# Graph attention on one core: the scores of a pair of octets computed in two halves, one ahead of the second octet's turn

## The chip, the core and the metric

The kernel runs on one NeuronCore of a Trainium2 chip. Its five engines are TensorE (matrix products, PE in the profile, with its weight loads as PEld), VectorE (DVE), ScalarE (ACT), GpSimd (POOL) and SyncE (SP); each runs its own queue of instructions in order, and they meet at semaphores. The metric is the device time of one execution in microseconds. The kernel before takes 4463.1 us (median of three runs, 4452.94 to 4477.56).

## What is computed

12500 nodes with 64 features, 400000 edges sorted by their destination. For each node up to 32 neighbours are gathered and pass through a masked self-attention, a pooling attention with one learned seed, and a small decoder; the result is added to the node's features and normalised.

```python
h = x @ w_lin + b_lin
dense = zeros((n, 32, 64)).at[edge_dst, pos].set(h[edge_src], mode='drop')
xb = _mab(dense, dense, enc..., mask)          # q k^T, softmax, times v; feed-forward
xp = relu(xb @ pma_lin_w + pma_lin_b)
p  = _mab(seed, xp, pma..., mask)              # one query per node
dd = _mab(p, p, dec...)
x  = layernorm(x + relu(nan_to_num(dd)))
```

where the scores of `_mab` are `einsum('bqd,bkd->bqk', q, k) / sqrt(d)`: for each node a 32 x 32 matrix in the first attention.

## The kernel before

**Tiling.** 32 neighbours of one node fill 32 partitions, so a tile of 128 partitions holds four nodes; eight such tiles are an octet (32 nodes), and there are 391 octets. A pair of tiles side by side, turned, has its features on 128 partitions (64 for each tile), so an octet is four such pairs (`PAIRS`) in 512 columns.

**Steps.** All engines walk the same software pipeline: step t works on octet t in its first stage, and on earlier ones in the later stages (`L_SCORES = 1`, `L_SOFTMAX = 2`, `L_NORM = 3`, `L_ATTEND = L_FF = L_PMA = 4`, `L_BACK = 5`, up to `L_Y = 15`). The order inside a step is written out by hand for each engine, in a function `step(s)`. 16 steps are written out at the start, then a loop of 16 steps a body runs (line 400, `steps`), then the rest. `has(lag)` holds in each step, `has_batch(lag)` in every second, `has_iteration(lag)` in every fourth. `s.octet(lag)`, `s.batch(lag)` and `s.iteration(lag)` are counts for the waits: how many octets, pairs or groups of four lie before.

**Storage.** `gathered` has 8 buffers of an octet, `qT` 4 and `hT` 8 slots of 512 columns. PSUM has 8 banks: `B_Q` for turned queries, `B_HX` for turned inputs and for `xp` turned back, `B_S` and `B_S + 1` for the scores of a pair of octets, `B_AV`, `B_FF`, `B_POOL`, `B_SEED`. The scores have no second buffer: VectorE must have read those of the last pair (its multiplication L1112 into `probs`, semaphore `p_norm`) before new ones are written.

**TensorE's step, in order.** L678 attention times values (waits for `p_diag` and `h2_sb`); in some steps matmuls of the decoder (L782, L780) and L693; L702 turns `xp` back and L710 takes the pooling's scores; L717 feed-forward (waits for VectorE's `h`, semaphore `h2_sb`); every fourth step L724, the pooling (waits for `y_ok`, set by VectorE's L1237); L666 the turn of octet t's queries and inputs, two groups of four transposes (waits for the gather to land); L751 the second product (waits for VectorE's `xb`); and in odd steps the scores: four small matmuls of the counts in every second of these (L761, L762) and 64 products at L769, which the profile shows as 128 matmuls and 128 weight loads. A product takes 64 rows and 32 columns of the array; it needs `qT` and `hT` of octet t-1 or t, which ScalarE copies from PSUM after the turn (L836 and the `hT` copy, semaphores `q_sb` and `h_sb`).

**The others.** VectorE: `h` (L1064), the mask and sums of the softmax (L1087 to L1112), `xb` (L1125), the maximum and difference (L1132, L1136), the transposes into `probs_diag` (L1215), `rows` (L1237), the pooling (L1184, L1190), and every fourth step a search of the edge list (L971 to L991). ScalarE: copies and exponentials (L791, L832, L836, L844). GpSimd: eight gathers a step (L574), which wait for `av_ps`, the end of L678 of the octet that had the buffer. SyncE: rows of the edge list.

Three helpers stand in the rows as lines of their own: `wait` (L122), `wait_apart` (L131), which also counts the wait in `pe_passed`, and `fin_op` (L780, L782).

Of the kernel before, what the change touches and what calls it, by code (L numbers as in the profile page):

```python
# [32 lines left out]
P = 128  # L33
D = 64
DEG = 32
QUADS = P // DEG
OCT = 8
PAIRS = OCT // 2
OCTS_PER_IT = P // (QUADS * OCT)
RING = 8  # L40
# [14 lines left out]
L_SCORES = 1  # L55
# [62 lines left out]
def wait(eng, sem, count):  # L118

    if isinstance(count, int) and count <= 0:  # L120
        return
    eng.wait_ge(sem, count)  # L122


def wait_apart(eng, sem, count, passed):

    if isinstance(count, int) and count <= 0:
        return
    eng.wait_ge(sem, count)
    if not isinstance(count, int):  # L130
        eng.sem_inc(passed, 1)  # L131


def gnn_kernel(nc, a, out):
# [17 lines left out]
    def tiles_of(octet):  # L152
        if not isinstance(octet, int):
            return OCT
        return min(max(-(-N // QUADS) - octet * OCT, 0), OCT)
# [11 lines left out]
    with ExitStack() as ctx:  # L167
        def sb(name, shape, dt=F32):
            return ctx.enter_context(nc.sbuf_tensor(name, shape, dt))

        def sem(name):
            return ctx.enter_context(nc.semaphore(name))
# [7 lines left out]
        qT = sb("qT", [P, 4, 512])  # L180
        hT = sb("hT", [P, RING, 512])
# [98 lines left out]
        ps = ctx.enter_context(nc.psum_tensor("ps", [P, 8, 512], F32))  # L280
        B_Q, B_HX, B_S, B_AV, B_FF, B_POOL, B_SEED = 0, 1, 2, 4, 5, 6, 7
# [55 lines left out]
        q_sb = sem("q_sb")  # L337
        h_ps = sem("h_ps")
        h_sb = sem("h_sb")
        s_ps = sem("s_ps")  # L340
# [17 lines left out]
        p_norm = sem("p_norm")  # L358
# [32 lines left out]
        pe_passed, pool_passed, dve_passed = sem("pe_passed"), sem("pool_passed"), sem("dve_passed")  # L391
# [192 lines left out]
        def _(pe):  # L584
# [18 lines left out]
            for lo in range(0, SAMPLES, 512):  # L603
                hi = min(lo + 512, SAMPLES)
# [16 lines left out]
            for c in range(CHUNKS):  # L621
# [9 lines left out]
                for k in range((min((c + 1) * CHUNK, ITS) - c * CHUNK) // 2):  # L631
                    for h in range(2):
                        mm = pe.matmul(ps[:, 4 + c % 2 - 2 * h, k * ROW:(k + 1) * ROW],
                                       turned[D * h:D * h + D, c % 2, k * P:(k + 1) * P],
                                       wtab[D * h:D * h + D, :], start=True, stop=True)
# [26 lines left out]
            def turn(s, c, bank):  # L662

                for p in range(PAIRS):
                    lo = 2 * p * ROW + c
                    mm = pe.transpose(ps[:, bank, p * P:(p + 1) * P],  # L666
                                      gathered[:, s.slot(0, RING), lo:lo + 2 * ROW - 2:3], ident[:, :])
                return mm

            def step(s):  # L670
                if s.has(L_ATTEND):
# [3 lines left out]
                    for p in range(PAIRS):  # L675
                        for h in range(2):
                            lo = (2 * p + h) * ROW + 2
                            mm = pe.matmul(ps[D * h:D * h + D, B_AV, p * P:(p + 1) * P],  # L678
                                           gathered[:, s.slot(L_ATTEND, RING), lo:lo + ROW - 2:3],
                                           probs_diag[:, s.slot(L_ATTEND, 4) // 2,  # L680
                                                      OCT * h + PAIRS * s.slot(L_ATTEND, 2) + p, :],
                                           start=True, stop=True)
# [11 lines left out]
                if s.has(L_BACK):  # L694
# [6 lines left out]
                    for p in range(PAIRS):  # L701
                        mm = pe.transpose(ps[:, B_HX, p * P:(p + 1) * P],  # L702
                                          xp[:, s.slot(L_BACK, 2), p * P:(p + 1) * P], ident[:, :])
# [5 lines left out]
                    for p in range(PAIRS):  # L709
                        mm = pe.matmul(ps_seed[DEG * c:DEG * c + DEG, :], seed_u[:, 6 - 2 * p:38 - 2 * p],  # L710
                                       xp[:, s.slot(L_BACK, 2), p * P:(p + 1) * P],
                                       start=(p == 0), stop=(p == PAIRS - 1))
# [6 lines left out]
                if s.has_iteration(L_POOL):  # L719
# [3 lines left out]
                    for c in range(OCTS_PER_IT):  # L723
                        mm = pe.matmul(ps[DEG * c:DEG * c + DEG, B_POOL, :],  # L724
                                       weights2[:, c].rearrange("p t a -> p (t a)"),
                                       xp_rows[:, (s.slot(L_POOL, RING) + c) % RING, :], start=True, stop=True)
# [5 lines left out]
                if s.has_iteration(L_OUT):  # L732
                    if s.has_iteration(L_WEIGHTS):
                        wait(pe, weights2_ok, s.iteration(L_WEIGHTS) + 1)
                    fin_op(s, L_OUT, decr_ok, ps_fin[:, 0:D], decr, ident)
                if s.has(0):

                    wait(pe, q_sb, s.octet(0))
                    landed = tiles_of(s.octet(0))
                    if landed:  # L740
                        pe.wait_ge(g_in[s.slot(0, RING)], s.round(0) * (16 * OCT) + 16 * landed)
                    turn(s, 0, B_Q).then_inc(q_ps, 1)

                    if s.has(L_BACK):
                        wait(pe, back_sb, s.octet(L_BACK - 1))
                    else:
                        wait(pe, h_sb, s.octet(0))
                    turn(s, 1, B_HX).then_inc(h_ps, 1)
# [2 lines left out]
                    pe.matmul(ps[:, B_FF, :], pma_diag[:, :], xb[:, s.slot(L_PMA, 2), :], start=True, stop=True  # L751
                              ).then_inc(pma_ps, 1)
                if s.has_batch(L_SCORES):
                    wait(pe, p_norm, s.batch(L_SCORES))
                    wait(pe, q_sb, s.octet(L_SCORES - 2))
                    wait_apart(pe, h_sb, s.octet(L_SCORES - 2), pe_passed)
                    if s.has_iteration(L_SCORES):
                        m = s.iteration(L_SCORES)
                        wait_apart(pe, count_ok, m + 1, pe_passed)
                        par = s.slot(L_SCORES, RING) // OCTS_PER_IT  # L760
                        pe.matmul(ps_counts[:, 0:QUADS], fold, count_quad[:, par, :], start=True, stop=True)  # L761
                        pe.matmul(ps_counts[:, QUADS:QUADS + 1], pool_perm, count[:, par, :], start=True, stop=True)  # L762
                    for par in range(2):
                        for p in range(PAIRS):
                            for q in range(QUADS):
                                for h in range(2):
                                    lo = p * P + DEG * q
                                    hi = D * h
                                    mm = pe.matmul(  # L769
                                        ps[DEG * q:DEG * q + DEG, B_S + h,  # L770
                                           (PAIRS * par + p) * DEG:(PAIRS * par + p + 1) * DEG],
                                        qT[hi:hi + D, s.slot(L_SCORES - par, 4), lo:lo + DEG],
                                        hT[hi:hi + D, s.slot(L_SCORES - par, RING), lo:lo + DEG],
                                        start=True, stop=True)
                    mm.then_inc(s_ps, 1)
            def fin_op(s, lag, ready, out_, lhs, rhs):

                wait_apart(pe, ready, s.iteration(lag) + 1, pe_passed)
                if rhs is ident:
                    mm = pe.transpose(out_, lhs[:, :], rhs[0:lhs.shape[0], 0:lhs.shape[0]])  # L780
                else:
                    mm = pe.matmul(out_, lhs[:, :], rhs[:, :], start=True, stop=True)  # L782
                mm.then_inc(fin_ps, 1)

            steps(pe, step)


# [513 lines left out]
```

## Time and profile before

| | |
|---|---|
| median of three runs | 4463.1 us |
| the profiled execution | 4480.94 us |
| its span, first to last instruction | 4479.1 us |
| instructions | 129856 |
| mean granted TensorE clock | 0.871 |

The profile shows that one execution. Its page gives each engine's busy time, the queues of the DMAs, the chain of waits and the costliest groups; the trace behind it gives the single instructions. In a row of a group stand busy time and mean duration of one, then the idle time of the engine ahead of these instructions and what ended it; "issue" stands where no semaphore was found. Matmuls are pipelined and overlap each other, so their single durations add up to more than the time they take together; busy time is their union.

### The profile page before, as it was taken

What the parts mean: (1) busy time and instruction counts of PE and PEld (TensorE: products, weight loads), DVE (VectorE), ACT (ScalarE), POOL (GpSimd) and SP (SyncE); (2) the same over time, 40 slices, a digit from 0 to 9 for tenths busy, and PEclk for the clock granted to TensorE, in tenths of its full rate; (3) what the DMA queues carried; (4) which work ended last, traced back from release to release, by engine and by line L of the source; (5) the groups of instructions that cost most, each with busy time, mean ns of one, the idle gap of its engine ahead of it and who ended that gap; (6) DMA issues with size and microseconds to landing.
All of it is one profiled execution on the core that took longest, in us unless ns stands there. A gap on an engine that the chain in (4) does not pass through costs nothing.

```text
span 4479.1 us, 129856 instructions
## 1 busy us (share of the span) xinstructions
PE 3265.9 (73%) x43268; PEld 2069.9 (46%) x43268; DVE 3066.2 (68%) x7134; ACT 1163.8 (26%) x2208; POOL 3014.6 (67%) x3189
## 2 busy tenths in 40 slices
PE   4777776767777777777777676777776767777777
PEld 3444444545444444444444454544444544444444
DVE  4676676767667767676667676766676767667775
ACT  2222222222222222222222222222222222222322
POOL 3777766767667667676666676766666767667771
PEclk7888888889888988888889888888898888888988
DMA  5333332323233323232333232332333333323330
GB/s 193 87 90 88 88 80 78 83 77 84 79 80 84 80 78 83 79 82 78 80 80 81 78 83 79 80 80 78 83 80 80 82 80 82 79 78 87 82 100 16
DMA packets 179221, 371.68 MB, mean 83 GB/s; under 512 B 61453, under 2 KB 114357, under 8 KB 178501
## 3 DMA queue, kind: packets, MB, share of 16 engines
q0 software_dynamic: 154272, 325.79, 27.5%
q1 hardware_dynamic: 23909, 36.73, 2.6%
q8 instruction: 387, 6.34, 0.6%
q14 instruction: 333, 2.73, 0.2%
q10 hardware_dynamic: 320, 0.10, 0.0%
HBM read 349.58 MB, written 16.32 MB: 82 GB/s over the span
## 4 chain that ended last, share of the span: by engine, by line
PE 52%; issue 21%; DVE 18%; POOL 4%; ACT 4%; DVEq 1%; ACTq 0%; DMA 0%; SPq 0%; POOLq 0%
PE ps L717 10%; PE ps L710 7%; PE ps L769 7%; PE ps L666 6%; PE ps L678 5%; DVE windows L988 5%; PE ps L751 4%; PE ps L724 4%; POOL gathered L574 4%; PE ps L702 4%; DVE xb L1125 3%; PE ps L782 3%; DVE top L1132 3%; DVE h L1064 2%; DVE ps L1136 2%
## 5 line engine op out<-in xcount | busy, mean ns | idle before, releaser
L574 POOL DMA_INDIRECT gathered<-node_table,idx x3125 | 2961.4, 948 | 1295.1 <-issue 904.1
L1064 DVE SCALAR_TENSOR_TENSOR h<-ps,cols,hT 128x512 f32<-128x512 f32 x391 | 293.2, 750 | 736.2 <-PE ps L678 726.6
L717 PE MATMUL ps<-h,ff_diag 128*128 128x512 f32 x782 | 469.4, 684 | 244.1 <-DVE h L1064 244.0
L836 ACT ACTIVATE qT<-ps,cols 128x512 f32<-128x512 f32 x391 | 267.6, 685 | 1382.0 <-PE ps L666 1369.8
L678 PE MATMUL ps<-probs_diag,gathered 128*64 128x128 f32 x6256 | 487.3, 299 | 123.4 <-issue 120.6
L666 PE MATMUL ps<-ident,gathered 128*128 128x128 f32 x3128 | 535.5, 324 | 46.6 <-DMA gathered<-node_table,idx 46.6
L1215 DVE STREAM_TRANSPOSE probs_diag<-probs 32x512 f32<-32x512 f32 x784 | 549.0, 700 | 18.4
L666 PEld LDWEIGHTS ps<-ident,gathered 128*128 128x128 f32 x3128 | 445.1, 204 | 249.8 <-issue 243.4
L678 PEld LDWEIGHTS ps<-probs_diag,gathered 128*64 128x64 f32 x6256 | 393.3, 172 | 289.0 <-issue 278.1
L724 PE MATMUL ps<-xp_rows,weights 128*32 128x512 f32 x784 | 187.6, 1044 | 404.2 <-issue 403.7
L710 PE MATMUL ps<-xp,seed_u 128*32 128x128 f32 x3128 | 442.0, 288 | 0.0
L751 PE MATMUL ps<-xb,pma_diag 128*128 128x512 f32 x782 | 431.7, 636 | 2.8 <-DVE xb L1125 2.8
L791 ACT ACTIVATE xp_rows<-ps 128x512 f32<-128x512 f32 x391 | 233.4, 597 | 704.1 <-PE ps L702 695.9
L1125 DVE SCALAR_TENSOR_TENSOR xb<-ps,cols,h 128x512 f32<-128x512 f32 x391 | 292.3, 748 | 181.1 <-PE ps L717 180.5
L769 PE MATMUL ps<-hT,qT 64*32 64x32 f32 x25088 | 333.9, 203 | 56.2 <-issue 36.7
L702 PE MATMUL ps<-ident,xp 128*128 128x128 f32 x1564 | 264.9, 296 | 142.7 <-ACT xp L844 128.4
L769 PEld LDWEIGHTS ps<-hT,qT 64*32 64x32 f32 x25088 | 278.4, 107 | 185.3 <-issue 175.9
L710 PEld LDWEIGHTS ps<-xp,seed_u 128*32 128x32 f32 x3128 | 325.1, 115 | 79.7 <-issue 72.5
L832 ACT ACTIVATE ps<-ps 128x512 f32<-128x512 f32 x196 | 114.1, 582 | 741.6 <-DVE ps L1136 741.6
L844 ACT ACTIVATE xp<-ps,cols 128x512 f32<-128x512 f32 x391 | 271.1, 693 | 83.7 <-PE ps L751 69.9
L988 DVE COPY_PREDICATED windows<-below_bits,windows 128x128 int32<-128x128 int32 (+8 forms) x882 | 214.1, 243 | 105.9 <-DVE windows L988 11.6
L717 PEld LDWEIGHTS ps<-h,ff_diag 128*128 128x128 f32 x782 | 124.1, 200 | 330.5 <-issue 329.3
(197 smaller groups left out, 3324.3 us busy)
## 6 DMA issues: line engine op xcount, KB each, us to landing
windows<-win_table SPq DMA_DIRECT2D x6016, 2.8 KB
gathered<-node_table,idx POOLq DMA_INDIRECT x3125
node_table<-gathered SPq DMA_DIRECT2D x24, 384.0 KB, 2.9
out_rows<-rows SPq DMA_DIRECT2D x5, 416.0 KB
win_table<-in_dst SPq DMA_DIRECT2D x1, 1716.0 KB
win_table<-in_src SPq DMA_DIRECT2D x1, 1716.0 KB
rows<-in_x SPq DMA_DIRECT2D x2, 640.0 KB, 5.2
rows<-in_x SPq DMA_DIRECT2D x1, 768.0 KB, 7.2
```

The source lines that it names most:

```text
L574: pool.indirect_dma_start(out=gathered[:, s.slot(0, RING), t * ROW:(t + 1) * ROW], out_offset=None, in_=table, in_offset=bass.IndirectOffs ...
L666: mm = pe.transpose(ps[:, bank, p * P:(p + 1) * P], gathered[:, s.slot(0, RING), lo:lo + 2 * ROW - 2:3], ident[:, :])
L678: mm = pe.matmul(ps[D * h:D * h + D, B_AV, p * P:(p + 1) * P], gathered[:, s.slot(L_ATTEND, RING), lo:lo + ROW - 2:3], probs_diag[:, s.slo ...
L702: mm = pe.transpose(ps[:, B_HX, p * P:(p + 1) * P], xp[:, s.slot(L_BACK, 2), p * P:(p + 1) * P], ident[:, :])
L710: mm = pe.matmul(ps_seed[DEG * c:DEG * c + DEG, :], seed_u[:, 6 - 2 * p:38 - 2 * p], xp[:, s.slot(L_BACK, 2), p * P:(p + 1) * P], start=(p ...
L717: pe.matmul(ps[:, B_FF, :], ff_diag[:, :], h2[:, s.slot(L_FF, 2), :], start=True, stop=True).then_inc(ff_ps, 1)
L751: pe.matmul(ps[:, B_FF, :], pma_diag[:, :], xb[:, s.slot(L_PMA, 2), :], start=True, stop=True).then_inc(pma_ps, 1)
L769: mm = pe.matmul(ps[DEG * q:DEG * q + DEG, B_S + h, (PAIRS * par + p) * DEG:(PAIRS * par + p + 1) * DEG], qT[hi:hi + D, s.slot(L_SCORES - ...
L988: V.copy_predicated(src_win[:, 0:far], below_bits[:, b:b + 1].broadcast_to((P, far)), src_win[:, 1 << b:(1 << b) + far]).then_inc(shifted, 1)
L1064: V.scalar_tensor_tensor(h2[:, s.slot(L_H2, 2), :], ps[:, B_AV, :], c_("bo1", P), hT[:, s.slot(L_H2, RING), :], ALU.add, ALU.add).then_inc ...
L1125: V.scalar_tensor_tensor(xb[:, s.slot(L_FF, 2), :], ps[:, B_FF, :], c_("ff_b", P), h2[:, s.slot(L_FF, 2), :], ALU.add, ALU.max).then_inc(x ...
L1215: V.transpose(probs_diag[lo:lo + DEG, s.slot(L_NORM, 4) // 2, :, lo:lo + DEG], pr[lo:lo + DEG, :].rearrange("p (t j) -> p t j", j=DEG)).th ...
```

## The change

The scores' loop becomes a function `scores_of(s, par)`, one half of 32 products. The half of octet t-1 (par 0) is issued ahead of the turn of octet t, behind the pooling and the decoder's matmuls; the half of octet t (par 1) stays at the end of the step, behind L751 and the matmuls of the counts. The wait for `p_norm` goes with the first half. The first half has waits of its own for `q_sb` and `h_sb`, for the copies of octet t-1. `s_ps`, for which the softmax waits, is set behind the second half as before.

The numbering of the halves: in `qT` slot `L_SCORES - par` holds octet t-1 for par = 0 and octet t for par = 1.

```diff
+                if s.has_batch(L_SCORES):
+                    wait(pe, p_norm, s.batch(L_SCORES))
+                    wait(pe, q_sb, s.octet(L_SCORES - 1))
+                    wait_apart(pe, h_sb, s.octet(L_SCORES - 1), pe_passed)
+                    scores_of(s, 0)
                 if s.has(0):
 
                     wait(pe, q_sb, s.octet(0))
@@ -751,7 +756,6 @@
                 if s.has_batch(L_SCORES):
-                    wait(pe, p_norm, s.batch(L_SCORES))
                     wait(pe, q_sb, s.octet(L_SCORES - 2))
                     wait_apart(pe, h_sb, s.octet(L_SCORES - 2), pe_passed)
                     if s.has_iteration(L_SCORES):
...
-                    for par in range(2):
-                        for p in range(PAIRS):
-                            for q in range(QUADS):
-                                for h in range(2):
...
-                    mm.then_inc(s_ps, 1)
+                    scores_of(s, 1).then_inc(s_ps, 1)
+
+            def scores_of(s, par):
+
+                for p in range(PAIRS):
+                    for q in range(QUADS):
+                        for h in range(2):
+                            lo = p * P + DEG * q
+                            hi = D * h
+                            mm = pe.matmul(
+                                ps[DEG * q:DEG * q + DEG, B_S + h,
+                                   (PAIRS * par + p) * DEG:(PAIRS * par + p + 1) * DEG],
+                                qT[hi:hi + D, s.slot(L_SCORES - par, 4), lo:lo + DEG],
+                                hT[hi:hi + D, s.slot(L_SCORES - par, RING), lo:lo + DEG],
+                                start=True, stop=True)
+                return mm
```

## Rows read from the trace of the kernel before

**Rows 1.** The page, busy time of each engine (share of the span, instructions).

```profile
PE 3265.9 (73%) x43268; PEld 2069.9 (46%) x43268; DVE 3066.2 (68%) x7134; ACT 1163.8 (26%) x2208; POOL 3014.6 (67%) x3189
```

**Rows 2.** The page, chain that ended last, shares of the span by engine.

```profile
PE 52%; issue 21%; DVE 18%; POOL 4%; ACT 4%; DVEq 1%; ACTq 0%; DMA 0%; SPq 0%; POOLq 0%
```

**Rows 3.** Timeline of step 3 (modulo 4): start us, duration us, instruction, [idle before <- releaser].

```profile
2065.66 0.75 DVE L1064 SCALAR_TENSOR_TENSOR h<-ps,cols,hT 128x512 f32<-128x512 f32 x1
...
2066.56 2.05 PE L717 MATMUL ps<-h,ff_diag 128*128 128x512 f32 x2 [2.63 <-DVE h L1064]
...
2072.24 0.28 DVE L1237 SCALAR_TENSOR_TENSOR rows<-ps,nonempty,rows 128x64 f32 x1
...
2072.62 1.93 PE L724 MATMUL ps<-xp_rows,weights 128*32 128x512 f32 x8 [4.02 <-issue]
...
2074.49 1.98 PE L666 MATMUL ps<-ident,gathered 128*128 128x128 f32 x8
...
2077.35 1.29 PE L769 MATMUL ps<-hT,qT 64*32 64x32 f32 x128
2077.45 0.69 ACT L844 ACTIVATE xp<-ps,cols 128x512 f32<-128x512 f32 x1 [0.35 <-PE ps L751]
...
2079.76 0.75 DVE L1064 SCALAR_TENSOR_TENSOR h<-ps,cols,hT 128x512 f32<-128x512 f32 x1 [3.26 <-PE ps L678]
```

**Rows 4.** The page, a DMA queue and groups: busy us, mean ns, idle before, releaser.

```profile
q8 instruction: 387, 6.34, 0.6%
...
L574 POOL DMA_INDIRECT gathered<-node_table,idx x3125 | 2961.4, 948 | 1295.1 <-issue 904.1
...
L666 PE MATMUL ps<-ident,gathered 128*128 128x128 f32 x3128 | 535.5, 324 | 46.6 <-DMA gathered<-node_table,idx 46.6
...
L769 PE MATMUL ps<-hT,qT 64*32 64x32 f32 x25088 | 333.9, 203 | 56.2 <-issue 36.7
```

**Rows 5.** Windows over bursts of L769: length, PE, PEld busy, granted clock, DMA.

```profile
2077.34:2078.63 1.29, 1.28 (x128) 1.18 (x128) 1.00 0.37 84
...
2135.21:2137.85 2.64, 1.70 (x128) 1.38 (x128) 1.00 0.35 92
...
2179.77:2181.80 2.03, 1.85 (x128) 1.54 (x128) 1.00 0.39 106
2205.64:2207.07 1.43, 1.42 (x128) 1.31 (x128) 0.79 0.28 78
sum 14.63, PE 13.00 PEld 11.01; mean PE 1.62 PEld 1.38
```

**Rows 6.** Timeline, weight loads of three other bursts of L769.

```profile
2026.60 0.63 PEld L769 LDWEIGHTS ps<-hT,qT 64*32 64x32 f32 x62 [0.76 <-issue]
...
2118.38 1.01 PEld L769 LDWEIGHTS ps<-hT,qT 64*32 64x32 f32 x101 [0.76 <-issue]
2119.58 0.29 PEld L769 LDWEIGHTS ps<-hT,qT 64*32 64x32 f32 x20 [0.19 <-issue]
...
2137.58 0.16 PEld L769 LDWEIGHTS ps<-hT,qT 64*32 64x32 f32 x9 [1.04 <-issue]
```

**Rows 7.** Timeline of step 1 (modulo 4), around the turn.

```profile
2089.90 0.69 DVE L1112 TENSOR_TENSOR probs<-ps,share 128x512 f32<-128x512 f32 x1
...
2090.52 1.00 PEld L666 LDWEIGHTS ps<-ident,gathered 128*128 128x128 f32 x8 [0.17 <-issue]
2090.52 1.19 PE L666 MATMUL ps<-ident,gathered 128*128 128x128 f32 x8
...
2091.88 0.59 ACT L791 ACTIVATE hT<-ps 128x512 f32<-128x512 f32 x1
...
2092.81 0.36 PE L761 MATMUL ps<-count_quad,consts 128*128 128x4 f32 x2 [0.24 <-issue]
```

**Rows 8.** Timeline of step 1 one cycle earlier.

```profile
2047.21 0.69 DVE L1112 TENSOR_TENSOR probs<-ps,share 128x512 f32<-128x512 f32 x1
...
2047.94 1.19 PE L666 MATMUL ps<-ident,gathered 128*128 128x128 f32 x8
```

More of the change, by code:

```diff
@@ L762, in step @@
                         pe.matmul(ps_counts[:, QUADS:QUADS + 1], pool_perm, count[:, par, :], start=True, stop=True)
-                    for par in range(2):
-                        for p in range(PAIRS):
-                            for q in range(QUADS):
-                                for h in range(2):
[L767 to L774, printed above, removed]
-                    mm.then_inc(s_ps, 1)
+                    scores_of(s, 1).then_inc(s_ps, 1)
[12 more added lines that the diff above has]
+                return mm
             def fin_op(s, lag, ready, out_, lhs, rhs):
```

## The prediction, made before the changed kernel was run

> **What bounds the kernel now.** I call a step by its number modulo 4, since the one-in-four work (pooling, search, decoder) repeats in that rhythm; scores are computed in the odd steps. The page first [rows 1]: TensorE is busy 73% of the span, VectorE 68%, GpSimd 67%. None is full, so the limit is a chain that passes between engines, and the chain of waits names TensorE (52%) and VectorE (18%) [rows 2]. The timeline shows the hand-over. In step 2 VectorE runs the search behind its own work, so `h` of step 3 starts only at 2065.66 and ends at 2066.41; TensorE has idled 2.63 us for it in front of L717. Behind it VectorE does its share of the softmax, `xb`, four transposes and `rows` (L1237, ends 2072.52), and the pooling L724 starts at 2072.62 with 4.02 us of idle ahead of it: that is the wait for `y_ok`, although the row says "issue". From there TensorE goes on without a gap: pooling, turn (L666), L751, 128 score instructions in 1.29 us, then L678 of step 0, for which VectorE waits 3.26 us ahead of its next `h` [rows 3]. So what TensorE takes for scores at the end of steps 1 and 3 is on the path. GpSimd issues 3125 gathers of 948 ns, with 904.1 us of "issue" between 2959 of them, some 3,900 us in all [rows 4]: about 500 us below the span.
>
> **What a score burst costs.** 25088 score instructions in 196 bursts: busy 333.9 us, idle ahead of them 56.2 [rows 4], 390.1 together or 1.99 us a burst. An unbroken burst takes 1.29 us [rows 3]; 196 of them would take 252.8. So 137 us are lost inside bursts. The table of one loop body's eight bursts (2050 to 2207) gives 14.63 us against 8 x 1.29 = 10.32; it shows 1.29, 2.03 and 2.64 us for the same 128 instructions at full clock [rows 5]. TensorE waits for no data there, all inputs were there before the first matmul. The weight loads tell where the stream breaks: after 101 loads in 1.01 us, 0.19 us of nothing, then 20 more; in another, 1.04 us of nothing before the last 9 [rows 6]. With their matmuls some 200 instructions went out in 1 us. I read the breaks as instructions used faster than they are brought: queue 8, kind instruction, moves 387 packets, 6.34 MB, 16 KB each [rows 4]. A half burst of 64 would be over before load 101. One burst broke after 62 loads [rows 6], so this is no sharp limit.
>
> **The change, part by part.**
> 1. Half of each burst, 64 of 128 instructions, 0.65 of 1.29 us, goes ahead of the turn. Same work, same engine. Does it fill idle time? In step 3 the 4.02 us lie ahead of the pooling and the half is put behind it: no. In step 1 the turn has no idle ahead of it [rows 7]: no. Only the 13 waits for a gather, 46.6 us ahead of L666 [rows 4], could cover it: 13 x 0.65 = 8 us at most; I count zero, since a gather that is late sets the pace of the next ones too.
> 2. The breaks. Between the halves now lie the turn (1.19 us [rows 7]) and L751, about 2 us with some 24 instructions, in which others can be brought. If all the loss goes, 137 us are gained; if none, 0. The breaks at 101 and later are cured if the supply catches up in between, the one at 62 is not. I take about 70%: 95 us.
> 3. The wait for `p_norm` moves ahead of the turn. Queued behind it on TensorE are the turn, L751 and the rest of the step; ScalarE's copies wait for the turn. In step 3 VectorE finishes `p_norm` well before L1237, for which TensorE waits anyway: free. In step 1 it ends at 2089.90 + 0.69 = 2090.59, the turn has begun at 2090.52 [rows 7]; one cycle before, 2047.90 against 2047.94 [rows 8]. From the end of what is waited for to the first matmul it takes 0.15 us (`h` ends 2066.41, L717 starts 2066.56 [rows 3]) or, with two waits and a count in the queue, 0.34 (`hT` ends 2092.47, L761 starts 2092.81 [rows 7]). So each step 1 stops for 0.1 to 0.4 us, 0.25 by the middle: 98 x 0.25 = 25 us, between 10 and 39. The added waits for `q_sb` and `h_sb` are for copies a step old; in step 1 their instructions are in the 0.34, in step 3 they pass while TensorE works off the pooling.
> 4. One more switch between 64x32 tiles and the full array in each odd step. No row shows its price. Nearest: weight loads idle 0.17 us where the shape changes ahead of the turn, with no idle of the matmuls [rows 7]. Bounds 0 and 0.17 us, 0 to 33 us in 196 steps; the matmul row is the nearer, but the first matmul of tiles has nothing to overlap with, so 0.08: 15 us.
> 5. What gets late. The turn, both copies and `xp` come 0.65 us later, the end of the step does not, and the distance from the turn to the rest of the scores stays. `xp` ends at 2078.14, 0.79 us after the first score matmul (2077.35) [rows 3]; step 0 needs it behind L678. With half a burst there are 0.65 us plus the 1.1 us from the burst's end (2078.64) to `h` (2079.76), so 1.0 us of cover is left. GpSimd's wait for `av_ps` keeps its place.
> 6. The clock. After the idle of step 3 it is low (L724 1.93 us; the turn 1.98 us [rows 3] against 1.19 [rows 7]: 1.2 against 2.4 GHz). The half burst now lies in that stretch and the turn moves towards the full clock. A burst at a mean granted clock of 0.79 took 1.43 us instead of 1.29 [rows 5], so scores suffer less than a turn does: up to 0.2 us gained in each step 3, 20 us. If instead the full clock came back one turn later, 0.79 us lost, 77 us in 98 steps. I take 0 and keep both.
>
> Sum: -95 + 25 + 15 = -55 us. The profiled execution took 4480.94 us (span 4479.1), so 4426, 0.9877 of it; of the median of the runs shown, 4463.1, that is 4408 us.
>
> **Two rules that speak against it.** Rows 5 and 6 show 128 equal instructions in 1.29 to 2.64 us, and rows 4 packets of 16 KB. The Trainium skill, "Runtime: NRT & Kernel Launch", section Instruction fetch mechanics, says that blocks of 16 KiB are fetched ahead and that this is hidden because dispatch is slower than the fill. The trace agrees with the block, not with the hiding. By that rule part 2 would be 0 and the time that of rival A. Rows 7 show no idle of the matmuls at a change of shape. The Trainium skill, "TensorEngine Tiling (Array Packing)", section Key Properties, says that a change of tiling mode drains TensorE. By that rule part 4 would be at its upper bound, and the sum -37 us.
>
> **Rivals.**
> A, slower: the breaks are not relieved. If the supply catches up too slowly, the second half breaks where the burst did. For it: bursts of step 1 break although the microseconds ahead of them use few instructions. Against it: the breaks come after 1 us of running, not at the start. Price: parts 3 and 4 alone, +40 us: 4521, on the median 4503. It decides from the point where under 40 of the 137 us come back.
> B, no change: about 60 us relieved, and part 3 at 39 us or the clock back later in some steps: -20 to +20 us, 4443 to 4483.
> C, more: all 137 us go, the costs are 10 and 0, and the low clock falls on scores (20): -147, 4317.
> D, the change does not do what it says: the first half starts no sooner than the turn did, as its input arrives only then. In step 1 that is so; it has no time of its own, it is in part 3.
>
> **How the numbers follow.** Forecast 0.60, at 4408, its own range 4370 to 4438 (relief of about 65 to 133 us at these costs). A 0.14, B 0.20, C 0.06. The range for 8 in 10 leaves out A's price and C's: 4360 to 4480. Half a per cent, 22 us, is about what a measurement of this kernel can tell from no change. Faster by more: 0.57 of the forecast, C, and B's edge 0.01, together 0.64. Within: 0.03 of the forecast, 0.19 of B, 0.01 of A, 0.23. Slower: the rest of A, 0.13.
>
> **What would show it.** Busy plus idle of the score lines falls from 390 us to about 295, and half bursts of 0.65 us stand unbroken in the timeline: part 2. Breaks of 0.2 us in second halves: rival A. Idle of 0.1 to 0.4 us ahead of the first half in step 1, released by L1112: part 3. Idle of the matmuls at each switch: part 4. The duration of the turn in step 3, 1.98 or nearer to 1.19: part 6. The 391 steps are 24.4 loop bodies of 16, so a body should lose 55/24.4 = 2.3 us. The forecast is wrong if the breaks follow the place in the program and not the length of a burst.

## The result, and the profile after

The changed kernel takes 4319.0 us (median of nine runs, 4297.1 to 4333.9) against 4464.2 (ten runs): ratio 0.9666, 95% interval 0.9643 to 0.9689. The profiled execution took 4326.6 us, its span 4324.8, 154.3 below that of before. All ratios here leave out one execution, of the kernel before shifted by 64 places (experiment 1), that took 10609 us at a granted clock of 0.275. The lines of the changed kernel are 4 to 8 numbers higher behind the edit: L776 is the score line (L769 before), L756 the second product (L751), L1072 `h` (L1064), L1120 the multiplication that gives `p_norm` (L1112), L790 the decoder (L782).

The page after, answering to [rows 1, 2, 4]: busy time of each engine, the chain's shares by engine, and groups (busy us, mean ns, idle before, releaser).

```profile
PE 3184.4 (74%) x43268; PEld 2023.1 (47%) x43268; DVE 3063.0 (71%) x7134; ACT 1159.7 (27%) x2208; POOL 3014.9 (70%) x3189
...
PE 48%; DVE 23%; issue 21%; POOL 3%; ACT 2%; DVEq 1%; ACTq 0%; DMA 0%; SPq 0%; POOLq 0%
...
L666 PE MATMUL ps<-ident,gathered 128*128 128x128 f32 x3128 | 507.1, 311 | 53.9 <-DMA gathered<-node_table,idx 53.7
L678 PE MATMUL ps<-probs_diag,gathered 128*64 128x128 f32 x6256 | 462.3, 291 | 108.6 <-issue 103.6
...
L776 PE MATMUL ps<-hT,qT 64*32 64x32 f32 x25088 | 355.9, 211 | 12.8 <-DVE probs L1120 3.9
L702 PE MATMUL ps<-ident,xp 128*128 128x128 f32 x1564 | 252.9, 286 | 125.2 <-ACT xp L852 125.2
```

Two of these groups on the page of before, which the rows ahead of the prediction leave out:

```profile
L678 PE MATMUL ps<-probs_diag,gathered 128*64 128x128 f32 x6256 | 487.3, 299 | 123.4 <-issue 120.6
...
L702 PE MATMUL ps<-ident,xp 128*128 128x128 f32 x1564 | 264.9, 296 | 142.7 <-ACT xp L844 128.4
```

Here is the surprise. TensorE does the same 43268 matmuls in 81.5 us less busy time. The score line gives only 21 us of the 154 (390.1 to 368.7, busy and idle together). Lines that the change does not touch give more: L678 40 us (610.7 to 570.9), L702 29.5 (407.6 to 378.1), L666 21. VectorE's and GpSimd's busy times are within 3.2 us of those before.

Cut into steps (steps 0 to 15 of a body, mean of 21 loop bodies, from one start of L678 to the next, in us; the middle column is experiment 2 below):

```
steps of the body      before   whole burst, waits in front   after
1 and 2                18.16    18.30                         16.61
9 and 10               20.28    18.79                         16.81
11 and 12              25.82    26.62                         24.24
the ten others        114.64   115.02                        114.88
body                  178.91   178.73                        172.54
```

Six steps of sixteen give the whole gain, 6.6 us a body; the other ten give nothing. Of the 6.6 us, 4.1 lie in steps 2, 10 and 12, which compute no scores at all (1.06, 2.03 and 1.02). So I looked at steps 9 and 10 first. Timeline of TensorE in the kernel before, one body in which TensorE stops for long in the middle of the burst (start, duration, instruction, [idle before]), and windows over it (length, busy of PE, PEld, DVE, ACT, POOL, granted clock, DMA share, GB/s):

```profile
882.51 1.63 PE L769 MATMUL ps<-hT,qT 64*32 64x32 f32 x118
885.94 0.34 PE L769 MATMUL ps<-hT,qT 64*32 64x32 f32 x10 [1.80 <-issue]
886.21 1.97 PE L678 MATMUL ps<-probs_diag,gathered 128*64 128x128 f32 x16
...
889.98 1.92 PE L710 MATMUL ps<-xp,seed_u 128*32 128x128 f32 x8
```

```profile
882.00:886.00 4.00, 2.13 (x128) 1.88 (x132) 1.83 (x5) 0.74 (x2) 2.92 (x4) 0.91 0.33 83
886.00:890.50 4.50, 4.50 (x36) 3.37 (x36) 1.98 (x5) 0.41 (x1) 3.44 (x4) 0.50 0.32 87
```

The same place in the changed kernel:

```profile
857.66 1.04 PE L776 MATMUL ps<-hT,qT 64*32 64x32 f32 x64
858.63 1.17 PE L666 MATMUL ps<-ident,gathered 128*128 128x128 f32 x8
859.64 1.02 PE L756 MATMUL ps<-xb,pma_diag 128*128 128x512 f32 x2
...
861.41 1.00 PE L776 MATMUL ps<-hT,qT 64*32 64x32 f32 x64
862.34 1.13 PE L678 MATMUL ps<-probs_diag,gathered 128*64 128x128 f32 x16
```

Before, 118 score matmuls, then 1.80 us with nothing, then the last 10. Behind it the granted clock is 0.50, which is 1.2 GHz: L678 takes 1.97 us instead of 1.13, L710 1.92 instead of 1.06. After, no such stop and no low clock behind it. This stop costs twice: once itself and once in the step that follows. The kernel before shows it without any edit, since in 2 of its 21 bodies the long stop of step 9 is missing. Step 10 of such a body, and of one with the stop:

```profile
1423.37:1429.70 6.33, 6.33 (x46) 4.06 (x45) 4.86 (x12) 0.60 (x1) 4.80 (x6) 1.00 0.33 87
1598.98:1608.25 9.27, 9.27 (x51) 5.88 (x45) 4.95 (x12) 0.60 (x1) 6.86 (x8) 0.65 0.32 86
```

In the two bodies without the stop, step 10 takes 6.33 us at a granted clock of 1.00, as after the change (6.34); in the 19 others it takes 7.7 to 9.3 us at 0.65 to 0.79. The stops in steps 2 and 12 seldom do this: the mean clock of these steps is 0.98 and 0.99.

Where such stops lie, in the kernels of this study without the pooling's move: I numbered TensorE's instructions from the loop's jump, those of its queue included, and listed the places where more than 0.65 us pass inside L678 or the scores, or ahead of L702 behind the decoder's matmul, in more than two of 21 bodies.

```
kernel                           place: bodies of 21, mean us
before                           471: 15, 1.04;  2263: 19, 1.76;  2775: 16, 1.13
before, shifted by 64            407: 12, 1.53;   919: 21, 1.89;  2711: 11, 2.15
before, shifted by 128          1367: 20, 1.46;  3159: 12, 1.45
before, shifted by 192            23: 19, 1.88;  1303:  6, 1.85;  1815: 13, 1.90
whole burst, waits in front      466: 15, 0.95;  2258: 10, 1.97;  2770: 17, 1.58
split in steps 1 alone          2770: 19, 1.56
split in steps 3 alone           466: 15, 0.88;  2258: 18, 1.97
after                            none
after, shifted by 128            none
after, shifted by 192             18: 21, 2.25
half behind the turn             none
half ahead of the pooling        none
```

All places of the kernel before are 215 modulo 256, and queue 8, kind instruction, moves packets of 16384 bytes (6.34 MB in 387 [rows 4]). If a packet is such a block of 256, an instruction has 64 bytes (an estimate from the two numbers). The stops are at the edges between the blocks.

The packets of queue 8 say what the stops wait for. In each of the 50 long stops of the kernel before, TensorE goes on 1.13 to 1.48 us after the end of a packet (median 1.3), and the packet itself takes about 1 us. The same holds for all long stops of the eight kernels in the table that have any, 287 with a few that lie up to five places beside the one named: 1.13 to 1.63 us. At the same three edges of the changed kernel, where nothing stops, the packet has landed 1.4 to 3.0 us before TensorE gets there. From a packet's start to the first instruction behind the edge it is at least 2.1 us in these stops, and an unbroken burst of 256 instructions takes 1.29.

### The profile page after: what moved, and what is told of

Read it like the earlier page. It is cut to its first block, busy times and chain, and to the rows that moved or that the text cites. A ratio compares the mean times of both kernels' runs of the same rounds, so it can differ in the third digit from the quotient of the medians.

```text
span 4324.8 us, 130219 instructions
## 1 busy us (share of the span) xinstructions
PE 3184.4 (74%) x43268; PEld 2023.1 (47%) x43268; DVE 3063.0 (71%) x7134; ACT 1159.7 (27%) x2208; POOL 3014.9 (70%) x3189
## 3 DMA queue, kind: packets, MB, share of 16 engines
q8 instruction: 387, 6.34, 0.6%
## 4 chain that ended last, share of the span: by engine, by line
PE 48%; DVE 23%; issue 21%; POOL 3%; ACT 2%; DVEq 1%; ACTq 0%; DMA 0%; SPq 0%; POOLq 0%
PE ps L717 9%; PE ps L776 7%; PE ps L710 6%; PE ps L666 6%; PE ps L678 5%; DVE windows L996 5%; PE ps L724 4%; PE ps L756 4%; POOL gathered L574 3%; DVE xb L1133 3%; PE ps L702 3%; DVE top L1140 3%; PE ps L790 2%; DVE h L1072 2%; DVE flags L950 2%
## 5 line engine op out<-in xcount | busy, mean ns | idle before, releaser
L574 POOL DMA_INDIRECT gathered<-node_table,idx x3125 | 2961.7, 948 | 1141.4 <-issue 912.4
L1072 DVE SCALAR_TENSOR_TENSOR h<-ps,cols,hT 128x512 f32<-128x512 f32 x391 | 293.2, 750 | 633.3 <-PE ps L678 628.2
L717 PE MATMUL ps<-h,ff_diag 128*128 128x512 f32 x782 | 471.6, 687 | 242.9 <-DVE h L1072 242.9
L666 PE MATMUL ps<-ident,gathered 128*128 128x128 f32 x3128 | 507.1, 311 | 53.9 <-DMA gathered<-node_table,idx 53.7
L678 PE MATMUL ps<-probs_diag,gathered 128*64 128x128 f32 x6256 | 462.3, 291 | 108.6 <-issue 103.6
L678 PEld LDWEIGHTS ps<-probs_diag,gathered 128*64 128x64 f32 x6256 | 377.6, 169 | 271.0 <-issue 257.6
L724 PE MATMUL ps<-xp_rows,weights 128*32 128x512 f32 x784 | 186.8, 1040 | 405.3 <-issue 404.9
L666 PEld LDWEIGHTS ps<-ident,gathered 128*128 128x128 f32 x3128 | 427.8, 201 | 91.6 <-issue 75.3
L776 PEld LDWEIGHTS ps<-hT,qT 64*32 64x32 f32 x25088 | 298.0, 115 | 294.9 <-issue 267.4
L710 PE MATMUL ps<-xp,seed_u 128*32 128x128 f32 x3128 | 427.2, 281 | 0.0
L756 PE MATMUL ps<-xb,pma_diag 128*128 128x512 f32 x782 | 417.4, 617 | 1.8 <-DVE xb L1133 1.8
L776 PE MATMUL ps<-hT,qT 64*32 64x32 f32 x25088 | 355.9, 211 | 12.8 <-DVE probs L1120 3.9
L710 PEld LDWEIGHTS ps<-xp,seed_u 128*32 128x32 f32 x3128 | 316.5, 112 | 72.2 <-issue 69.0
L702 PE MATMUL ps<-ident,xp 128*128 128x128 f32 x1564 | 252.9, 286 | 125.2 <-ACT xp L852 125.2
L717 PEld LDWEIGHTS ps<-h,ff_diag 128*128 128x128 f32 x782 | 124.6, 200 | 327.2 <-issue 325.9
```

Source lines behind the costliest of these rows:

```text
L574: pool.indirect_dma_start(out=gathered[:, s.slot(0, RING), t * ROW:(t + 1) * ROW], out_offset=None, in_=table, in_offset=bass.IndirectOffs ...
L666: mm = pe.transpose(ps[:, bank, p * P:(p + 1) * P], gathered[:, s.slot(0, RING), lo:lo + 2 * ROW - 2:3], ident[:, :])
L702: mm = pe.transpose(ps[:, B_HX, p * P:(p + 1) * P], xp[:, s.slot(L_BACK, 2), p * P:(p + 1) * P], ident[:, :])
L717: pe.matmul(ps[:, B_FF, :], ff_diag[:, :], h2[:, s.slot(L_FF, 2), :], start=True, stop=True).then_inc(ff_ps, 1)
L776: mm = pe.matmul(ps[DEG * q:DEG * q + DEG, B_S + h, (PAIRS * par + p) * DEG:(PAIRS * par + p + 1) * DEG], qT[hi:hi + D, s.slot(L_SCORES - ...
L1072: V.scalar_tensor_tensor(h2[:, s.slot(L_H2, 2), :], ps[:, B_AV, :], c_("bo1", P), hT[:, s.slot(L_H2, RING), :], ALU.add, ALU.add).then_inc ...
```

## The experiments

Theory (length): blocks of 256 instructions are brought one ahead; a whole score burst uses up 256 instructions in 1.3 us, and where the edges lie so that most of a block is burst, the next has not come. Halves with the turn and L751 in between never use a block that fast. Rival (place): the change shifted the program by a few instructions and the stops went by luck. Second rival: the gain is the scores' new place, work moved into idle time or into the low clock.

**1. The kernel before, shifted.** The edit, with n = 64, 128 and 192:

```diff
         def _(pe):
+            for _pad in range(n):
+                pe.sem_inc(pe_passed, 1)
             pe.wait_ge(w_first, 16 * len(FIRST_LOADS))
```

> The kernel before with 64 semaphore increments put ahead of TensorE's first wait, so all its later instructions lie 64 places further in the program; they hide in the wait for the first weights or cost a few us. The trace of before shows three long stops of TensorE at fixed places of the loop body (mean 0.89, 1.59 and 0.97 us), 256 or a multiple of 256 instructions apart; the changed kernel has none. Theory length: whatever the shift, some of the eight unbroken runs of 256 score instructions swallow a whole block before the next has come, so 2 or 3 long stops a body remain, at other places: 4410 to 4520 us. Theory place: the change only shifted the program, and the stops go or come with the place; then one of the three shifts should give about 4330 us with whole bursts.

> As the shift by 64, by 128 places. Theory length: 2 or 3 long stops a body, 4410 to 4520 us. Theory place: a time near 4330 us at one of the shifts, with no long stop.

> As the shift by 64, by 192 places. Theory length: 2 or 3 long stops a body, 4410 to 4520 us. Theory place: a time near 4330 us at one of the shifts, with no long stop.

All their lines behind the edit are 2 numbers higher. Measured: 4466.2 us (ratio 0.9998, 0.9975 to 1.0021), 4489.2 (1.005, 1.0019 to 1.0081) and 4510.1 (1.0093, 1.0054 to 1.0132). The increments themselves cost more than I had said: TensorE's first matmul starts at 10.7, 20.5 and 30.3 us instead of 5.1. The loop body is free of that: 178.3, 178.8 and 179.3 us, against 178.9 unshifted. The grid of possible stops moved by exactly 64, 128 and 192 places (215, 151, 87 and 23 modulo 256), and the edges at which TensorE stops are now others, by other bursts. One of them (TensorE, shift by 128):

```profile
675.72 1.98 PE L771 MATMUL ps<-hT,qT 64*32 64x32 f32 x126
679.28 0.24 PE L771 MATMUL ps<-hT,qT 64*32 64x32 f32 x2 [1.58 <-issue]
679.51 1.41 PE L680 MATMUL ps<-probs_diag,gathered 128*64 128x128 f32 x16
```

That burst had no long stop unshifted. In the shift by 64 one lies in L678, behind its first matmul, in a step that follows a burst that was itself unbroken (1.30 us):

```profile
652.50 1.30 PE L771 MATMUL ps<-hT,qT 64*32 64x32 f32 x128
653.78 0.33 PE L680 MATMUL ps<-probs_diag,gathered 128*64 128x128 f32 x1
655.46 1.12 PE L680 MATMUL ps<-probs_diag,gathered 128*64 128x128 f32 x15 [1.36 <-issue]
```

So the burst that uses up the block and the stop that it causes need not be in the same line. With whole bursts two or three places with long stops stay in a body at each of the four positions (at the shift by 192 one of its three is of another kind, see experiment 3); rival place falls for the kernel before.

**2. The waits in front, the burst whole.** The edit against the changed kernel:

```diff
                     wait_apart(pe, h_sb, s.octet(L_SCORES - 1), pe_passed)
-                    scores_of(s, 0)
                 if s.has(0):
...
+                    scores_of(s, 0)
                     scores_of(s, 1).then_inc(s_ps, 1)
```

> The changed kernel with its three waits ahead of the turn, but all 64 products of the pair at the end of the step: the number and about the place of the instructions are those of the changed kernel, only the burst is whole again. Theory length: the long stops are back, 4440 to 4500 us, the price of the wait for p_norm alone is at most 98 x 0.25 = 25 us of it. Theory place: about that of the changed kernel, 4320 to 4350 us.

Measured: 4478.4 us, ratio 1.0022 (0.9988 to 1.0056). The program has as many instructions a body as the changed kernel (3666) and the same edges; the stops are back (466, 2258, 2770). The step from here to the change is 159 us, all of it from parting the burst and putting its first half ahead of the turn. The price of the wait for `p_norm` with the added waits is what lies between this and the kernel before: 10 us, with an interval from 5 us gained to 25 lost. In steps 5 and 13, which have no long stop in either, it is 0.25 and 0.22 us a step. A stop of this kernel:

```profile
1057.72 1.52 PE L776 MATMUL ps<-hT,qT 64*32 64x32 f32 x111
1061.40 0.36 PE L776 MATMUL ps<-hT,qT 64*32 64x32 f32 x17 [2.16 <-issue]
```

**3. The changed kernel, shifted.** Same edit as in 1.

> The changed kernel, shifted by 128 places in TensorE's program. Theory length: halves of 128 instructions with the turn and L751 between them never swallow a block faster than the next one comes, at any place: no long stop, 4300 to 4345 us. Rival: the changed kernel is lucky in its place, and one or two long stops a body appear here: 4360 to 4420 us.

> As the shift by 128, by 192 places. Theory length: no long stop, 4300 to 4345 us. Rival place: 4360 to 4420 us.

Measured: 4299.7 us (0.9611, 0.9553 to 0.9669), body 170.9; and 4388.2 us (0.9814, 0.9754 to 0.9875), body 174.2. The shift by 128 is as expected. The shift by 192 is not: there is a long stop after all, at place 18, in every body, and 25 us more of the difference are the increments at the start. It is of another kind. It has no burst ahead of it, but the loop's jump:

```profile
603.71 0.99 PE L778 MATMUL ps<-hT,qT 64*32 64x32 f32 x64
609.76 1.12 PE L680 MATMUL ps<-probs_diag,gathered 128*64 128x128 f32 x8 [5.07 <-issue]
613.12 1.12 PE L680 MATMUL ps<-probs_diag,gathered 128*64 128x128 f32 x8 [2.23 <-issue]
```

5.07 us for the jump, about as in the other kernels (4.9 us on the mean in the changed kernel, 4.8 in the kernel before), then 16 instructions and again 2.23 us: the jump landed just ahead of an edge, and the second block was not there either. The kernel before has the same stop at its shift by 192 (place 23). So place matters for the loop's entry, up to 2.3 us a body or about 50 us, and the changed kernel's figure holds for its own place: at the three positions tried (as it is, and shifted by 128 and 192) its body is 172.5, 170.9 and 174.2, with whole bursts 178.3 to 179.3. The idle time at the jump itself also changes with the place: it is 4.9 us in the changed kernel and 3.9 in its shift by 128, which is 1.0 of the 1.6 us between their bodies. Rival place gives a part of the noise between layouts, not the gain: in the kernel before and in the changed one the jump costs about the same.

**4. One kind of step split.** The edit against the changed kernel for steps 1 alone (for steps 3, 2 instead of 0):

```diff
-                    scores_of(s, 0)
+                    if s.slot(L_SCORES, OCTS_PER_IT) == 0:
+                        scores_of(s, 0)
                 if s.has(0):
...
+                    if not s.slot(L_SCORES, OCTS_PER_IT) == 0:
+                        scores_of(s, 0)
                     scores_of(s, 1).then_inc(s_ps, 1)
```

> The changed kernel, but the pairs of steps 3 are computed whole at the end of the step; only those of steps 1 are split. Its waits all stand ahead of the turn, as in the kernel with the waits in front and whole bursts (4478 us). By the step lengths in the two traces the split of steps 1 is worth 1.7 us in steps 1 and 2, 2.0 us in 9 and 10, 0.7 us in 5, 6, 13 and 14: 4.4 us a body, 96 us: 4380 us, with one long stop left behind the burst of step 11. If the gain comes from elsewhere (scores running in the low clock of step 3), about 4470.

> The other half of the change: only the pairs of steps 3 are split. The long stop behind step 11 goes (2.4 us with what follows it), steps 3, 7 and 15 gain nothing or lose 0.2 us for the switch: 1.8 us a body, 40 us: 4440 us, with two long stops left, at the bursts of steps 1 and 9. The two halves of the gain should add up to the whole, 160 us from 4478.

Measured: 4374.5 us (0.9787, 0.9757 to 0.9817) and 4426.0 us (0.9895, 0.9861 to 0.9928). From 4478.4 that is 104 and 52 us, together 156 of 159. One place with stops is left in the first, at 2770, and two in the second, at 466 and 2258, as expected. A stop at 2258 in the second:

```profile
1043.11 1.52 PE L779 MATMUL ps<-hT,qT 64*32 64x32 f32 x111
1046.52 0.37 PE L779 MATMUL ps<-hT,qT 64*32 64x32 f32 x17 [1.89 <-issue]
```

It came in 18 bodies of 21, against 10 in the trace of experiment 2, so a place's count differs between traces by that much. The second kernel gained 14 us more than I had said: its four steps 3 (3, 7, 11 and 15) are 1.1 us shorter together in a body than those of experiment 2, where I had expected nothing. Why they are is not shown. The split pays where the stops were, in the step that follows them too. In steps 3 the score work is put into the low clock, in steps 1 it is not, and steps 1 gain more. From experiment 2 to the change the four steps 3 lose 0.5 us of the 6.2 that a body loses, so the second rival can carry no more than about a tenth of the gain.

**5. The first half behind the turn.** Waits and first half moved from ahead of the turn to behind it, ahead of L751:

```diff
-                if s.has_batch(L_SCORES):
-                    wait(pe, p_norm, s.batch(L_SCORES))
-                    wait(pe, q_sb, s.octet(L_SCORES - 1))
-                    wait_apart(pe, h_sb, s.octet(L_SCORES - 1), pe_passed)
-                    scores_of(s, 0)
                 if s.has(0):
...
                     turn(s, 1, B_HX).then_inc(h_ps, 1)
+                if s.has_batch(L_SCORES):
+                    wait(pe, p_norm, s.batch(L_SCORES))
+                    wait(pe, q_sb, s.octet(L_SCORES - 1))
+                    wait_apart(pe, h_sb, s.octet(L_SCORES - 1), pe_passed)
+                    scores_of(s, 0)
                 if s.has(L_PMA):
```

> The first half of the scores with its waits stands between the turn and L751, so only L751 (1.0 us) and, in step 1, the counts lie between the halves, not the turn and L751 (2.2 us). The wait for p_norm is covered by the turn (1.19 us): 10 to 39 us less than in the changed kernel. Theory length, by the time between the halves: 260 instructions pass in about 2.4 us in step 3, less than in the changed kernel (3.5) and more than in a whole burst (1.3), so one shorter long stop a body may be back: 4290 to 4400 us. If halving alone is enough: 4280 to 4320. If it is the place ahead of the turn that matters: 4440 or more.

Measured: 4285.3 us (0.958, 0.9522 to 0.9638), no long stop, body 170.8. Halving is enough; the place ahead of the turn is not what pays. Steps 1, 5, 9 and 13 take 10.0 us each instead of 10.2 to 10.6: `p_norm` is there in time. Of the 34 us to the changed kernel this is only a part: the idle time called "issue" ahead of L678, which is the jump's, fell from 103.6 to 85.7 us, 18 of the 34. The stop does not come back although L751 (and in steps 1 the counts) alone parts the halves: two halves and 1 us between them leave the block enough time.

**6. The first half ahead of the pooling.** In steps 3 the first half and its waits go ahead of L724 and its wait for `y_ok`:

```diff
+                if s.has_batch(L_SCORES) and s.has_iteration(L_POOL):
+                    wait(pe, p_norm, s.batch(L_SCORES))
+                    wait(pe, q_sb, s.octet(L_SCORES - 1))
+                    wait_apart(pe, h_sb, s.octet(L_SCORES - 1), pe_passed)
+                    scores_of(s, 0)
                 if s.has_iteration(L_POOL):
                     wait(pe, weights2_ok, s.iteration(L_POOL) + 1)
...
-                if s.has_batch(L_SCORES):
+                if s.has_batch(L_SCORES) and not s.has_iteration(L_POOL):
```

> In steps 3 the first half goes ahead of the pooling, into the 4 us in which TensorE waits for y_ok; in steps 1 it stays where the change puts it. Each step 3 loses 0.75 to 0.95 us of TensorE on the path, 98 of them 74 to 93 us: 4225 to 4250 us, if nothing else becomes late. If the step is bound elsewhere (GpSimd's gathers: 16 x 10.0 us a body against 172.5), it gains less than 40 us.

Measured: 4279.8 us (0.9569, 0.9511 to 0.9627). 39 us better than the change, not 74 to 93. The idle ahead of the pooling fell by 109 us, from 405.3 in the changed kernel to 296.5, and that for `p_norm` rose from 3.9 to 19.9 (TensorE's waits):

```profile
PE ps L729 <- issue: 277.1, 89, 5.1
...
PE ps L781 <- DVE probs L1125: 19.9, 56, 1.6
PE ps L729 <- DVE rows L1250: 19.4, 7, 3.2
```

TensorE's busy time rose by 58 us, to 3242.2, for the same matmuls, while the mean granted clock fell from 0.882 to 0.875. Part of what the idle time gave went back into slower matmuls: -109 + 16 + 58 = -35 us.

**7. The pooling last.** With the half behind the turn, the pooling moved to the end of step 3; and the same move in the kernel before, with whole bursts.

```diff
-                if s.has_iteration(L_POOL):
-                    wait(pe, weights2_ok, s.iteration(L_POOL) + 1)
-                    wait(pe, y_ok, s.iteration(L_POOL))
...
                     scores_of(s, 1).then_inc(s_ps, 1)
+                if s.has_iteration(L_POOL):
+                    wait(pe, weights2_ok, s.iteration(L_POOL) + 1)
+                    wait(pe, y_ok, s.iteration(L_POOL))
...
```

> As with the half behind the turn (4285 us), and the pooling moved from ahead of the turn to the end of step 3, behind the scores. The 4 us in which TensorE waits for y_ok then lie behind turn, L751 and both halves, which fill them: up to 3.5 us a step 3. What comes late then: the pooled sums, for which TensorE waits behind step 0's L678 (VectorE 1.8 us for L1184 and L1190 against 1.1 us of L678), about 1 us back. Net 2 to 2.5 us in each of 98 steps: 4040 to 4100 us, but the gathers of GpSimd (10.0 us an octet, 391 octets, and what stands before and behind the steps) can bind first: 4120 to 4200 us is then my figure. No gain would mean that the wait for y_ok is itself set by what TensorE does later.

> The kernel before (whole bursts, waits as before) with the pooling moved to the end of step 3. With halves the same move gave 4110 us and a loop body of 162.4 us, which is GpSimd's 130 gathers of 0.948 us with 0.30 us behind each, 162.5 us: GpSimd binds there. If TensorE's long stops and the low clock behind them still count, they return here with about 5 us a body in steps 1, 2, 9, 10 and 12, partly hidden by GpSimd: 4150 to 4230 us. If GpSimd's pace hides them whole, 4110 to 4130 us, and the split has no worth once the pooling is moved.

Measured: 4109.9 us (0.919, 0.9163 to 0.9218) and 4110.2 us (0.9203, 0.9155 to 0.925), the latter at the lower edge of what I had said for the case that GpSimd's pace hides everything. Turn, second product and scores now fill the wait for `y_ok`. Both kernels have a body of 162.4 to 162.8 us, which is 130 gathers of GpSimd at 0.948 + 0.30 us = 162.2. In the group of the gathers (busy, mean ns, idle before) almost nothing but that spacing is left, where the changed kernel still has 1141.4 us idle, 912.4 of them the spacing:

```profile
L574 POOL DMA_INDIRECT gathered<-node_table,idx x3125 | 2961.3, 948 | 952.5 <-issue 946.1 <-PE ps L678 6.4
```

Once GpSimd binds, split or whole is the same: the breaks of TensorE are hidden. They are still there: the kernel with whole bursts stops at place 475 in 13 of 21 bodies, 0.92 us on the mean. These two are the fastest versions found, and the single move of the pooling makes 354 us of difference to the kernel before.

## Why the prediction was wrong

It forecast 4408 us, 4360 to 4480; 4319 lies outside. The direction was right, and so was the kind of mechanism: instructions used faster than they are brought, cured by splitting the burst (experiments 1, 2 and 4, and the packets of queue 8).

The step that failed is part 2, the relief of 95 us; it measures 159 us (waits in front to change). Inside the bursts the 95 were nearly right. Count the places inside a run of score matmuls where more than 0.15 us pass from one start to the next: before, 280 short ones (up to 0.65 us, 74.6 us together) and 22 long ones (39.1 us); after, 163 short ones (32.9 us) and no long one. That is 81 us. What the forecast put at nothing is what the stops cost outside the bursts. I counted only what was lost inside the lines of the scores, 137 us. Two of the three places with long stops lie behind bursts, at 471 inside L678 and at 2775 ahead of L702, and were in rows that I did not read: L678 had 120.6 us of "issue" in front of it, of which I knew only the loop's jump. And I took the 1.04 us stop [rows 6] for its own length, while in other bodies it was longer and drew a low clock over the next step: step 10 took 8.37 us on the mean, after the change 6.34. I had a row at hand for the size of this (the 1.43 us burst at a clock of 0.79 [rows 5]) and used it only for part 6.

The sign that I had named for part 2 did not come either. Busy plus idle of the score lines was to fall from 390 us to about 295; it is 368.7. The halves are not unbroken: each of the two shown above, 1.04 and 1.00 us long, has one break of about 0.25 us near its end. And the first halves of steps 3 run at a granted clock of 0.50 and take 0.99 to 1.13 us on the mean, against 0.75 for an unbroken one at the full clock.

I also gave the weight to the wrong breaks. The many breaks of 0.2 us in the bursts of rows 5 and 6 are what I meant to cure. Steps 5 and 6, 13 and 14 had only these, and gained nothing to speak of: they lie in the ten other steps, 114.64 before and 114.88 after. What the halves saved in such breaks the costs took back.

Part 1 held: no idle time was filled; the waits for gathers went from 46.6 to 53.7 us. Part 3 held within its bounds of 10 to 39 us: experiment 2 gives 10 us (-5 to 25) for 25, and its 0.22 to 0.25 us in steps 5 and 13 would be 22 to 25 us in 98. In the trace of the changed kernel 0.49 us lie between the starts of L790 and the first half in steps 1, against 0.36 between L782 and the turn before: 12 us in 98. Part 4: an unbroken half takes 0.747 us, two of them 0.20 more than a whole burst of 1.29, of which about 0.07 lies over the next group (in the rows above 857.66 + 1.04 against 858.63). So about 0.13 us a split, 26 us, in the upper part of my bounds. Part 5 held: the waits ahead of L702 for `xp` went from 128.4 to 125.2 us, those ahead of L717 from 244.0 to 242.9. Part 6 came to little: the turn behind the half in step 3 takes 1.4 us by its start-to-start mean instead of 1.7, but the four steps 3 with their two switches gained 0.45 us together in a body. In place of -95 + 25 + 15 = -55 us the runs give -159, the cost of the switches within it, and +10: -149, against 145 measured.

Rival A fell, with the rule behind it that the fetch is hidden: hiding fails where a burst of 256 instructions in 1.3 us makes up most of a block. The rule of the Trainium skill, "Runtime: NRT & Kernel Launch", section Instruction fetch mechanics, has the block of 256 instructions right, as the places show; the same section says that a taken branch breaks the sequential prefetch, and the 5.07 us at the jump followed by 2.23 us at the next edge agree. B fell. C named 4317, two microseconds from the result, but by luck: it took 137 us of relief inside the bursts, where 81 came, and costs of 10 and 0 us, where 10 to 25 and 26 came; the losses behind the bursts, which it left out too, made up the rest. The last sentence of the prediction, that it is wrong if the breaks follow the place and not the length, asked the wrong question: they follow both. The edges are fixed places, and whether an edge stops TensorE depends on how fast the instructions ahead of it were used. What is not shown is when the fetch of a block begins: in the bodies with a stop that was 0.6 to 1.2 us (median of a place) after TensorE had entered the block before at some places, and 2.8 to 9.5 us at others.

The statement on GpSimd was off as well. I put it 500 us below the span; with its fill and drain it binds at 4110, 354 us below.

## What to carry to other kernels

Where an engine runs a dense burst of short instructions, compare its length with the engine's instruction blocks: idle time called "issue" in the middle of one line, or in the line behind a burst, at the same place in each pass of the loop, is a sign of it. Parting the burst with 1 us or more of other work cured it at both places tried; a new layout of the program can add or remove such a stop at a loop's entry, so differences of 1 to 2% between two edits want a shifted copy of each beside them (one kernel's body took 170.9, 172.5 and 174.2 us at three positions). And read the largest idle first: the 4.02 us ahead of the pooling were worth 354 us, more than twice the change, by moving nine lines.

## What the runs showed of the hardware

TensorE's stops at the edges of blocks of 256 instructions took 0.9 to 2.3 us on the mean of a place, and came in 6 to 21 of 21 passes. They ended 1.13 to 1.63 us after a 16 KB packet of queue 8 had landed, 287 times of 287. A stop of 1.8 us inside otherwise dense work was followed by 4.5 us at 1.2 GHz; in the same step of the two bodies without it the clock stayed at 2.4 GHz. A jump back of the loop cost 3.9 to 4.9 us on the mean of a kernel, with the pooling in its old place, and 2.2 us more where the target lay 18 instructions ahead of an edge. In a row of 192 semaphore increments TensorE took 0.15 us for each; 25 us of it delayed its first matmul. Filling idle time with matmuls went with a lower mean granted clock in one case (experiment 6, 0.882 to 0.875) and with a higher one in another (experiment 7, 0.885 to 0.908).
